# Waiting for every eighth indirect transfer in the sort and the gathers of a graph kernel

### What does this kernel compute?

```python
def _agg(entity_emb, relation_emb, head, tail, relation_type):
    head_emb = entity_emb[head]
    tail_emb = entity_emb[tail]
    rel_emb = relation_emb[relation_type]
    ricci = _l2_normalize(tail_emb + rel_emb)
    hyper_head = expmap0(head_emb)
    hyper_tail = expmap(tail_emb, hyper_head)
    hyper_rel = expmap(rel_emb, hyper_head)
    res = project(mobius_add(hyper_tail, hyper_rel))
    res = jax.nn.relu(logmap(res, hyper_head) + ricci * 1e-07)
    sums = jnp.zeros((n_entities, 64), res.dtype).at[head].add(res)
    counts = jnp.zeros((n_entities,), res.dtype).at[head].add(1.0)
    return sums / jnp.clip(counts, 1.0, None)[:, None]

x = _layernorm(x + L0(x))   # _agg, then l2_normalize, twice
x = _layernorm(x + L1(x))   # two rounds: segment sum by row, a GRU
x = _layernorm(x + L2(x))   # two SAGE convolutions
x = _layernorm(x + L3(x))   # two SAGE convolutions
```

### What does the change do?

GpSimd gets a wait ahead of every eighth scatter of a batch (4 in each of 40 batches) and ahead of every eighth gather of a group (3 in each of 104 groups), until all transfers issued so far on that buffer's semaphore have landed. Nothing else is changed.

```diff
                     until(pool, staged, 2 * i + (h + 1))
                     for c in range(HC):
+                        if c and c % 8 == 0:
+                            pool.wait_ge(sent[h], (i * HC + c) * 16)
                         pool.indirect_dma_start(
                             out=payload[:, :], out_offset=bass.IndirectOffsetOnAxis(ap=addr[:, h, c:c + 1], axis=0),
                             in_=stage[:, h, c, :], in_offset=None,
...
                 until(pool, rows_free, 2 * i + (m * FREE + h + 1))
                 for t in range(G):
+                    if t and t % 8 == 0:
+                        pool.wait_ge(S["gathered", m][h], (i * G + t) * 16)
                     pool.indirect_dma_start(
                         out=rows[:, h, t, :], out_offset=None, in_=table_hyp[:, :],
                         in_offset=bass.IndirectOffsetOnAxis(ap=pay[:, h, t, 0:1], axis=0)).then_inc(S["gathered", m][h], 16)
```

### Where does the old version spend its time?

One profiled execution on the slowest core, in us unless ns is written; L12 is line 12 of the kernel. 1 busy time (PEld: TensorE's weight loads), 2 busy tenths in 40 slices (PEclk: granted clock), 3 DMA queues, 4 the chain that ended last, 5 costly groups with the idle time before them and its releaser, 6 DMA issues. The chain is left out here.

```text
span 20836.8 us, 236077 instructions
## 1 busy us (share of the span) xinstructions
PE 11790.5 (57%) x91170; PEld 10316.4 (50%) x91170; DVE 8095.6 (39%) x14652; ACT 1892.1 (9%) x3455; POOL 7507.8 (36%) x6602
## 2 busy tenths in 40 slices
PE   2223226545551455555455555466666697979897
PEld 1111115444440444444444444466666697979787
DVE  5444446445551666666466666300200201010101
ACT  0000001111110111111111111000100100000000
POOL 4455453777777555554455555000000000000000
PEclk6555556665565555555555555699899898989999
DMA  9800005555552344443344444699799696989699
GB/s 356 325 1 1 1 1 150 119 116 122 119 116 54 112 118 117 120 119 103 106 120 119 117 118 120 145 234 241 162 236 240 176 369 243 370 296 367 245 362 316
DMA packets 4230517, 3579.64 MB, mean 172 GB/s; under 512 B 3190028, under 2 KB 3543584, under 8 KB 4135413
## 3 DMA queue, kind: packets, MB, share of 16 engines
q1 hardware_dynamic: 3652213, 3055.65, 47.4%
q0 software_dynamic: 397504, 181.65, 7.1%
q10 hardware_dynamic: 179712, 327.24, 5.0%
HBM read 2223.07 MB, written 682.34 MB: 139 GB/s over the span
## 5 line engine op out<-in xcount | busy, mean ns | idle before, releaser
L737 POOL DMA_INDIRECT room<-table_hyp,pay x3328 | 3373.4, 1014 | 3016.0 <-DVEq L2086 1833.5
L1008 PE MATMUL pair<-room,side 128*128 x6656 | 1583.1, 427 | 3078.1 <-DMA side<-head_turned 2602.3
L1085 PE MATMUL pair<-room,side 128*128 128x192 bf16 x30694 | 2772.0, 251 | 859.4 <-DMA side<-mat 836.9
L1085 PEld LDWEIGHTS pair<-room,side 128*128 128x128 f16 x30694 | 2580.6, 100 | 1013.6 <-DMA side<-mat 637.2
L1085 PE MATMUL pair<-room,onehot 128*128 128x192 bf16 x31058 | 2771.8, 249 | 510.6 <-DMA onehot<-mat 492.3
L1008 PEld LDWEIGHTS pair<-room,side 128*128 128x128 f32 x6656 | 1453.8, 326 | 3191.9 <-issue 3188.7
L724 POOL DMA_INDIRECT mat<-sc x1664 | 2573.4, 1547 | 979.3 <-issue 454.7
L1085 PEld LDWEIGHTS pair<-room,onehot 128*128 128x128 f16 x31058 | 2569.2, 99 | 677.5 <-DMA onehot<-mat 587.2
L2197 DVE TENSOR_REDUCE acc<-pair 128x128 f32<-128x384 f32 (+1 forms) x314 | 145.2, 524 | 5881.1 <-PE pair L1085 5881.1
L755 POOL DMA_INDIRECT sc<-table_lin,heavy_idx x6 | 5.7, 943 | 6726.9 <-DMA table_lin<-room 6726.9
L709 POOL DMA_INDIRECT payload<-room x1600 | 1555.1, 972 | 1598.8 <-DVEq L1646 1123.7
(11 more groups left out here) (442 smaller groups left out, 14572.0 us busy)
## 6 DMA issues: line engine op xcount, KB each, us to landing
mat<-xs SPq DMA_DIRECT2D x208, 1568.0 KB
onehot<-mat SPq DMA_DIRECT2D x308, 1024.0 KB, 8.0
side<-mat SPq DMA_DIRECT2D x280, 1024.0 KB, 7.9
onehot<-mat SPq DMA_DIRECT2D x264, 896.0 KB, 7.4
side<-mat SPq DMA_DIRECT2D x240, 896.0 KB, 7.4
side<-head_turned ACTq DMA_DIRECT2D x832, 256.0 KB
onehot<-head_hots SPq DMA_DIRECT2D x208, 1024.0 KB
head_turned<-side ACTq DMA_DIRECT2D x416, 256.0 KB
```

Source lines behind the costliest of these rows:

```text
L737: pool.indirect_dma_start(out=rows[:, h, t, :], out_offset=None, in_=table_hyp[:, :], in_offset=bass.IndirectOffsetOnAxis(ap=pay[:, h, t, ...
L1008: last = nc.tensor.matmul(ps_heads[q % 2][:, j * TW:j * TW + TW], sel_t[:, q % 2, j * P:j * P + P], flat_tab[:, bass.ds(b * TW, TW)], star ...
L1085: last = nc.tensor.matmul(banks[c // 2][:, D3 * (c % 2):D3 * (c % 2) + D3], block_, x3[:, sources[k], :], start=j + k == 0 and c % 2 == 0, ...
```

### What were the times without the change?

| | us |
|---|---|
| time, median of 3 runs (lowest, highest) | 18185.98 (18180.87, 18191.63) |
| span of the profiled execution | 20836.8 |
| sort, first and last scatter of GpSimd start in the profile | 112.6, 3153.4 |
| hyperbolic passes, first and last gather start in the profile | 6712.4, 13095.5 |
| GpSimd, mean of one scatter (x1600), one gather (x3328) | 0.972, 1.014 |
| share of the passes' stretch 6700:9800 busy: TensorE, VectorE, GpSimd | 51%, 64%, 54% |

### What was predicted before the run?

It took VectorE and TensorE to set the pace, with some 850 us of pauses nearly all absorbed by GpSimd's waits; 18185.98 plus 0 to 15 us exposed gave 18192 us, range 18150 to 18270 us.

### What happened to the run time?

New time over old: 1.0558, so slower.

The kernel with the pauses takes 19192.28 us (median of 4 runs, 19183.29 to 19223.48), the kernel before 18183.42 us beside it. The ratio is 1.0558, with a 95% interval of 1.0543 to 1.0573: it is slower by 1009 us. The prediction was 18192 us, which is no change beyond the noise.

The account below looks back on a forecast made before the run.

Parts of the forecast that it names:

- VectorE and TensorE set the pace and GpSimd follows: In the sort and the hyperbolic passes, GpSimd was taken to sit idle until VectorE released rows or staged addresses.
- 28.1 us of idle time a batch and 18.5 us a group: GpSimd's waits for VectorE: 1123.7 us in 40 waits in the sort, 1833.5 us in 99 waits in the passes.
- its way to the other side: Groups too short for idle time, or pauses of 6 us and more: some 2 us exposed in each of 104 groups, about 18400 us.
- all slower outcomes: Whole kernel slower by over 0.2%: chance 0.16, beside 0.76 for within 0.2%.
- The length of a pause: Landing of about 1.2 us at the sort's end, with resumption 1.5 to 2 us a pause; 6 to 8 us a batch.
- the 5 to 6 us of the prediction: In the passes, the estimated time of a group's three pauses, said to fit into the idle 18.5 us.
- some 850 us more of GpSimd's time: Total of all pauses in the sort and the passes, as added to GpSimd.
- nearly all of it was to come out of GpSimd's idle time: Sort and passes: pauses nearly all taken from GpSimd's waits, leaving 0 to 15 us exposed.
- The pauses burden GpSimd alone: Sort and passes: the change adds pauses to GpSimd and to no other engine.
- a gain was unlikely: Thinner gathers would have to speed up the loads TensorE waits for; faster by over 0.2% got chance 0.08.
- the end of the sort was read as released by TensorE: VectorE goes on at 3160.13, not released by GpSimd, so the last batch's 6 to 8 us mostly overlap that work.
- the two buffers: Rows and addresses have two buffers, so a group's landing has yet more room than GpSimd's own idle time.

### Why was the prediction wrong?

**The main cause.** GpSimd has almost no idle time in the two stretches when the kernel runs as it does in the timed executions, and at every pause it stands still until its transfers have landed. In the sort it issues 1,600 scatters back to back, in 2048 us, 1.28 us each (0.97 us of making descriptors and a gap of 0.30 us), and VectorE waits for them. In the passes descriptors and gaps take it 42 us of a group's 46.5 us. With the sort's pauses alone the kernel took 500 us more, with the passes' alone 506 us more, together 1009 us; with as many waits that were already met, it took 18159.94 us beside 18160.35 us.

**The step that failed: "VectorE and TensorE set the pace and GpSimd follows", with 28.1 us of idle time a batch and 18.5 us a group.** The waits stand in the profile (though 112.2 of the sort's 1123.7 us come before the first batch, which leaves 25.9 us a batch), but its span, 20836.8 us, was 2651 us above the timed median. The same kernel profiled once more had a span of 18212.3 us; there GpSimd waited for addresses only at the sort's start, and for rows 2.8 us a group. Without an eighth of its scatters the kernel took 252 us less, which shows GpSimd as the bottleneck of the sort before. The prediction knew that the unprofiled execution is shorter and named it as its way to the other side, but gave all slower outcomes 0.16, and put this one at about 18400 us: 2 us in each group of the passes and nothing in the sort, a fifth of what was lost. A sum would have weighed it: the slack that the prediction drew on was 1123.7 + 1833.5 = 2957 us, and 2651 us of the profile did not exist in a timed run. The dense passes, with the DMA engines 94% busy, and the adding into the matrix, with GpSimd busy or in its fixed gap for 3028 of 3558 us, had far less idle time to lose.

Even in that profile VectorE's work did not set the pace of the sort. GpSimd waited for VectorE, but VectorE had itself stood for 33 us in each of 25 of the 40 batches, with TensorE idle too. The wait, and one instance of it:

```profile
DVE room L1632 <- remote: 827.7, 25, 33.3
```

```profile
436.80 0.67 PE L789 MATMUL pair<-onehot,before 125*125 125x490 bf16 x1
...
463.78 0.97 POOL L709 DMA_INDIRECT payload<-room  x1 [0.30 <-issue]
470.62 0.67 DVE L1632 TENSOR_TENSOR room<-pair,onehot 125x490 f32<-125x490 f32 x1 [33.31 <-remote]
```

L1632 waits for the matmul of L789, which was over at 437.5 us; VectorE went on 33 us later, 5.9 us after GpSimd had made the batch's last scatter. "remote" means that the profile found no instruction that ended just then and released it. At the end of the sort the prediction read the same word as TensorE setting the time; there TensorE's last matmul was over at 3126.6 us, 34 us before VectorE went on.

**The length of a pause: estimated at 1.5 to 2 us, measured at 3.3 us in the sort and 2.8 us in the passes.** The estimate came from the last landing of the sort, in a quiet moment. GpSimd's pauses in the sort of the changed kernel, first those up to 960 us, then the rest:

```profile
POOL payload L711 <- DMA payload<-room: 301.7, 44, 8.3
```

```profile
POOL payload L711 <- DMA payload<-room: 224.9, 116, 3.9
```

Up to about 960 us zeros are written to the matrix at nearly 400 GB/s on another queue, and a pause lasts 6.9 us; later it lasts 1.9 us, as estimated (three of them are 4.5 to 6 us, not the 5 to 6 us of the prediction). So this size was right in the quiet part of the sort only; why a pause lasts 2.8 us in the passes was not tested. The term of the sum that was mis-sized is thus "some 850 us more of GpSimd's time": the pauses measured, 526.6 + 856.1 us, less 0.30 us of gap for each of the 466, are 1243 us. The larger error is that nearly all of it was to come out of GpSimd's idle time: the kernel became 1009 us longer.

**What was right.** The pauses burden GpSimd alone, and idle time of GpSimd does absorb them where there is any: the kernel with the pauses of the passes alone had 719 us of added standing, of which 506 us were seen. The wait for rows, which fell from 253.0 to 20.2 us, covers the difference, and with an eighth of the gathers left out the passes did not become shorter. That a gain was unlikely, as the transfers stay the same, held as well: busy times before and after agree stage by stage. **What was wrong beside it:** the end of the sort was read as released by TensorE, so that the last batch's pauses would be covered. In the second profile of before VectorE passed that wait for TensorE after 4.0 us, did the work behind it and then stood for 28.8 us until the last scatters had landed; with the pauses it stood for 42.49 us. And the two buffers gave the landings no more room: with the pauses VectorE waited for the gathers in all 104 groups, 628.3 us in total.

The Trainium skill, "DMA: Bandwidth & Descriptors", section "Anatomy of one DMA — SWDGE (gpsimd) path", puts the fixed cost of one such transfer at about 2.0 us. The trace agrees in its quiet part, with a median of 2.1 us from a scatter's start to its landing; beside the zero writes the median is 7.1 us and the largest 8.5 us.

The Trainium skill, "Perfetto Trace Analysis", section "DMA Instruction — SWDGE (GPSIMD)", says that the recorded end of such an instruction is the end of making descriptors and not of the data's movement. The trace agrees: the instruction of a scatter ends after 0.97 us, and when GpSimd waits for its landing, it goes on 1.9 us after that end in the quiet part. Without a pause the next scatter starts 0.30 us after that end, while the last one is still in flight; with a pause the flight of every eighth is laid bare.

### What carries over to other kernels?

Before slack is read from a profile, compare its span with the timed median; where the two differ by 14.6%, as here, list the idle time of each stretch and ask which of it must be missing in a timed run, or take another profile. Then follow each wait to the work that should have ended it: where that work was over 33 us before, the waiting engine is no pacemaker. An engine that only issues transfers can be the bottleneck of a stage though it is busy for 36% of the whole span: what counts is whether the next issue follows the last one after the fixed gap, and each wait for a landing in its stream then costs up to the flight of a transfer, less what idle time the engine had. The quickest test of such a bottleneck is to leave out a fraction of the engine's work and see whether the time falls by just that much.

### What did the runs show that was not expected?

One profiled execution of the kernel before lasted 20836.8 us, and a later one 18212.3 us, with the same instructions and the same busy times. In the longer one VectorE stood for 33.1 us in the mean in 25 batches of the sort, for a matmul of TensorE that was long over. Each of these waits ended 5.6 to 6.0 us after the end of GpSimd's last scatter of the batch, so the word that the matmul was done came only when GpSimd had stopped issuing. In the passes VectorE and ScalarE had such waits too, and the seven other profiles, one of them of the same kernel, have none. What caused it was not found out. That it was the profiling of a kernel without pauses is refuted by the second profile; that it is rare is only suggested by its absence in the seven others.
